# Three fp32r passes in place of f32 products for the eight fixed tiles of the dispatched half

## What was changed

In the eight fixed tiles the up products take the weights' high and low fp32r parts, which the dense half already uses, and a high and a low part of the transposed rows. So each of the four products of 128 columns becomes three passes: high by high, high by low, low by high. ScalarE writes the high part where it wrote the f32 rows; a new VectorE subtraction (`slots_low`), one a tile, writes the low part, and TensorE waits for it. The seven overflow tiles and every down product stay f32.

```diff
+        xsH, xsL = b2x[:, 0:3], b2x[:, 3:6]
@@ ScalarE
-                act.activation(xsT[:, r % 3], bank[3 + r % 2][:, 0:P], ACT.Copy).then_inc(xs_ev, 1)
+                act.activation((xsH if r < E0 else xsT)[:, r % 3], bank[3 + r % 2][:, 0:P], ACT.Copy).then_inc(xs_ev, 1)
@@ TensorE, slots_product
                     pe.wait_ge(xs_ev, r - 1)
+                    pe.wait_ge(xs_lo, min(r - 1, E0))
@@ TensorE, tile_w13
+                if r < E0:
+                    pe.wait_ge(xs_lo, r + 1)
+                    high, low = w13[(r + 1) % E1]
                 for c in range(4):
-                    ins = pe.matmul(bank[r % 3][:, c * P:(c + 1) * P], tile_w(r)[:, c * P:(c + 1) * P], xsT[:, r % 3],
-                                    start=True, stop=True)
+                    dst = bank[r % 3][:, c * P:(c + 1) * P]
+                    if r < E0:
+                        ins = three(dst, high[:, c], low[:, c], xsH[:, r % 3], xsL[:, r % 3])
+                    else:
+                        ins = pe.matmul(dst, tile_w(r)[:, c * P:(c + 1) * P], xsT[:, r % 3], start=True, stop=True)
@@ VectorE
+            def slots_low(r):
+                v.wait_ge(xs_ev, r + 1)
+                v.tensor_tensor(xsL[:, r % 3], bank[3 + r % 2][:, 0:P], xsH[:, r % 3].bitcast(F32),
+                                ALU.subtract).then_inc(xs_lo, 1)
...
             accumulate(FIRST - 2)
+            slots_low(0)
+            slots_low(1)
             tile_gated(0)
+            slots_low(2)
             accumulate(FIRST - 1)
             tile_gated(1)
             for r in range(TILES - 2):
+                if r + 3 < E0:
+                    slots_low(r + 3)
                 tile_gated(r + 2)
                 slots_out(r)
```

More of the change, by code:

```diff
@@ L355, in build @@
         xs_ev = sem("xs_ev")
+        xs_lo = sem("xs_lo")
         ys_st = [sem(f"ys_st{b}") for b in range(Y_BUFS)]
```

## The computation

```python
shared = jax.nn.silu(xt @ sw1) * (xt @ sw3) @ sw2
scores = xt @ gate_w.T
_, idx = jax.lax.top_k(scores + biases, K)              # K = 2 of E = 8 experts
...
h = jax.nn.silu(jnp.einsum('td,edh->eth', xt, w1)) * jnp.einsum('td,edh->eth', xt, w3)   # 128 -> 256
y = jnp.einsum('eth,ehd->etd', h, w2)                    # 256 -> 128
...
out = jnp.einsum('te,etd->td', comb, y) + shared
```

## Baseline

| | |
|---|---|
| median of 3 runs | 201.69 us (201.56 to 203.26) |
| profiled execution | 202.53 us, span 200.8 us |
| TensorE matmul (PE) busy | 186.1 us, 93% of the span |
| TensorE weight load (PEld) busy | 163.5 us, 81% |
| VectorE (DVE) busy | 138.9 us, 69% |
| ScalarE (ACT) busy | 102.1 us, 51% |
| granted TensorE clock, mean | 0.991 of full speed |
| first and last up product of a tile | 151.1 us and 171.3 us |

### Profiler output for the unedited kernel

How to read it: one execution, slowest core, us unless ns; L and a number is a source line. 1 busy time by engine, 2 the same in 40 slices (tenths; PEclk the granted TensorE clock), 3 DMA queues, 4 the chain that set the end, 5 groups by cost and what they waited for, 6 DMA issues and landing times. The chain is left out here.

```text
span 200.8 us, 4159 instructions
## 1 busy us (share of the span) xinstructions
PE 186.1 (93%) x1372; PEld 163.5 (81%) x1372; DVE 138.9 (69%) x505; ACT 102.1 (51%) x312; POOL 100.9 (50%) x127
## 2 busy tenths in 40 slices
PE   5799999899999699899899999999899999899991
PEld 5699798798889479676669798888699999788891
DVE  0268876778969998879799756886754343446575
ACT  2001879678698967985854661233133444132220
POOL 6248797992847385529999620258800000047300
PEclk9999969999999999999999999999999999999999
DMA  5969999600000000000000000039660111112103
GB/s 112 409 271 317 399 371 397 186 0 0 3 0 2 2 3 0 0 0 5 0 3 0 0 3 0 0 92 304 264 196 3 42 50 42 52 28 57 39 0 104
DMA packets 11909, 18.86 MB, mean 94 GB/s; under 512 B 1112, under 2 KB 8176, under 8 KB 11632
## 3 DMA queue, kind: packets, MB, share of 16 engines
q1 hardware_dynamic: 11040, 17.37, 24.5%
q0 software_dynamic: 512, 1.05, 1.7%
q10 hardware_dynamic: 336, 0.17, 0.4%
HBM read 15.58 MB, written 3.01 MB: 93 GB/s over the span
## 5 line engine op out<-in xcount | busy, mean ns | idle before, releaser
L818 ACT ACTIVATE gru<-bank 128x512 f32<-128x512 f32 x20 | 11.9, 597 | 31.0 <-PE bank L857 31.0
L582 POOL TENSOR_TENSOR h<-h,x_all 128x512 f32<-128x512 f32 x15 | 19.2, 1278 | 12.7 <-DVE x_all L1449 9.8
L628 POOL DMA_INDIRECT x_all<-ys,slot x8 | 7.7, 966 | 34.4 <-DMA ys<-w2c 32.2
L1211 PEld LDWEIGHTS bank<-m_w,gru 128*128 128x128 f32 x160 | 19.0, 192 | 1.7 <-issue 1.2
L1211 PE MATMUL bank<-m_w,gru 128*128 128x128 f32 x160 | 19.4, 275 | 0.8 <-DVE h L1561 0.8
L1549 DVE TENSOR_TENSOR gru<-gru,bank 128x512 f32<-128x512 f32 x20 | 13.6, 687 | 8.9 <-PE bank L857 6.0
L506 POOL TENSOR_TENSOR rstd<-ve,expo 128x4 f32<-128x4 f32 x8 | 8.2, 1020 | 22.8 <-DVE ve L1270 22.7
L742 ACT ACTIVATE sqy<-bank 128x128 f32<-128x128 f32 x64 | 16.8, 280 | 5.3 <-PE bank L974 5.3
L1449 DVE SCALAR_TENSOR_TENSOR x_all<-bank,coef,m_gamma 128x128 f32<-128x128 f32 x64 | 18.0, 345 | 0.6
L974 PEld LDWEIGHTS bank<-w2c,x_all 128*128 128x128 f32 x128 | 16.8, 191 | 0.9
L974 PE MATMUL bank<-w2c,x_all 128*128 128x128 f32 x128 | 16.8, 274 | 0.0
(11 more groups left out here) (270 smaller groups left out, 519.7 us busy)
## 6 DMA issues: line engine op xcount, KB each, us to landing
m_w<-in_m_w SPq DMA_DIRECT2D x1, 3456.0 KB, 18.4
x_all<-in_x SPq DMA_DIRECT2D x1, 1536.0 KB, 6.9
x_all<-in_m_w SPq DMA_DIRECT2D x4, 384.0 KB, 5.0
x_all<-in_x SPq DMA_DIRECT2D x1, 1152.0 KB, 8.8
att_w<-in_m_w SPq DMA_DIRECT2D x3, 384.0 KB, 4.9
m_w<-in_m_w SPq DMA_DIRECT2D x2, 512.0 KB, 4.2
xs<-nothing SPq DMA_DIRECT2D x1, 960.0 KB, 20.7
ys<-w2c SPq DMA_DIRECT2D x15, 64.0 KB, 1.5
```

What stands on the lines that cost most here:

```text
L582: g.tensor_tensor(half(h, hf), half(h, hf), uu[:, u % 2], ALU.add).then_inc(added, 1)
L818: act.activation(sa[:, q % 3], bank[q % 3][:], ACT.Silu).then_inc(silu_rdy, 1)
L1211: ins = pe.matmul(y1(u, i)[:, i * D:(i + 1) * D], hid1[:, u % 2, c, i * P:(i + 1) * P], m1_w[:, e, (4 + c) * P:(5 + c) * P], start=c == 0, ...
```

## Timing with the edit

| | before | after |
|---|---|---|
| median of 4 runs | 201.93 us (201.56 to 203.26) | 205.75 us (205.39 to 206.46) |
| profiled execution | 202.53 us, span 200.8 us | 205.56 us, span 203.8 us |
| TensorE matmul (PE) busy | 186.1 us, 1,372 | 189.0 us, 1,404 |
| TensorE weight load (PEld) busy | 163.5 us, 1,372 | 166.7 us, 1,404 |
| VectorE busy | 138.9 us, 505 | 140.3 us, 513 |

The account below looks back on a forecast made before the run. TensorE was taken to bound the tile stage; four more pairs a tile, 0.44 us, made 3.5 us over eight tiles, so 201.7 + 3.5 = 205.2 us. The stated forecast was 205.3 us, range 202.5 to 209 us.

Parts of the forecast that it names:

- The main cause: Fixed tiles' up products: twelve pairs replace eight at about 0.11 us each, 0.44 us more a tile, 3.5 us over eight tiles.
- The load, not the columns, sets the pace: Tile up products: at 128 columns or fewer the weight load sets about 0.11 us a pass, though fp32r streaming needs about 0.06.
- the way to no change: Fixed tiles: faster fp32r weight loads, 0.075 us a pass, would keep the time at 201.7 us; chance of within 1% 0.14.
- the danger upward: Fixed tiles: narrow fp32r passes at 0.22 us each, 2.7 us a tile, 216 us in all; no separate chance given.
- VectorE's subtraction: Tile stage: an estimated 0.3 us like VectorE's copies, with a whole tile of slack, adding nothing.
- All of it reaches the end: Behind the tiles: TensorE is busy to the end and the gather moves along, so all 3.5 us should reach the end.

## Review

### Why the prediction was right

**The main cause.** The change swaps eight pairs of weight load and matmul in each fixed tile for twelve, and at 128 columns a pair costs about 0.11 us whatever its number format. That is 4 x 0.112 = 0.45 us more a tile and 3.6 us over eight tiles; the tile stage grew from 21.76 to 25.37 us, by 3.61 us, and the kernel from 201.93 to 205.75 us. Without the third pass, so with eight fp32r passes a tile and the whole rest of the change kept, the kernel took 202.25 us beside 202.12 us of the kernel before (ratio 0.9991 to 1.004): only the count of pairs was left to explain the loss.

**The load, not the columns, sets the pace.** The prediction read this from eight narrow f32 pairs elsewhere in the kernel, 0.11 us apart, and from one fp32r load that followed another after 0.11 us. It was the step with the least evidence under it. For the fp32r passes it held; for the f32 products it is half of the story. The table has the kernels that differ only in the passes of the fixed tiles:

| passes in the fixed tiles | columns | us from start to start | time |
|---|---|---|---|
| 8 of f32 | 64 | 0.111 | 201.46 (one run) |
| 8 of f32 | 128 | 0.111 | 201.93 |
| 12 of fp32r | 64 | 0.112 | 206.33 where the clock stayed full, about 215 where it fell |
| 12 of fp32r | 128 | 0.112 | 205.75 |
| 12 of fp32r | 256 | 0.119 | 206.45 (one run) |

The Trainium skill (TensorE: Matmul & The Clock Gate, section LDWEIGHTS) states a load time of about P / 1.2 ns, P being the number of weight columns, thus an estimated 107 ns for 128; the spacing of 0.112 us lies 5% above it. The same page of the Trainium skill (section Weight-path perf modes) says that the fast weight load brings "no win fp32". The rows agree for f32, and the fp32r loads, 0.112 us apart, came no closer either.

What the prediction left out is that the 128 columns of an f32 pass take as long as its load. These rows are from the trace of the kernel before:

```profile
72.02 0.11 PEld L986 LDWEIGHTS bank<-ident,comb 128*8 128x8 f32 x2 [0.36 <-issue]
...
72.02 1.05 PE L986 MATMUL bank<-ident,comb 128*8 128x128 f32 x8
...
101.32 0.61 PE L1069 MATMUL bank<-att_w,xT 128*32 128x256 f32 x8
101.75 0.29 PE L1073 MATMUL bank<-other_img,own_img 128*32 128x256 bf16 x4
101.86 0.61 PE L1069 MATMUL bank<-att_w,xT 128*32 128x256 f32 x8
```

The eight f32 passes at 72.02 us have weights of only 8 columns, and still come (1.05 - 0.27) / 7 = 0.111 us apart, 0.27 us being the length of one. In attention four products run side by side on 32 weight columns each: their two f32 passes of 256 columns take 101.75 - 101.32 = 0.43 us, so 0.22 us a pass, and the bf16 pass behind them 0.11 us. An f32 pass thus streams 256 columns in 0.22 us where an fp32r pass took 0.119 us, and 128 columns in an estimated 0.108 us. At 128 columns the f32 products were at both limits at once, and the fp32r passes at that of the load alone. This changes nothing in the sum, as both limits give 0.11 us, but it does for wider products (below).

A rival is a fixed cost of each pair, whatever its load. No run changed the width of the weights to test it. The rows do not fit it: the first two loads of 8 weight columns took 0.11 us together, the longer of them 0.10 us alone, so they started 0.01 us apart, where the first two of 128 columns in a dense unit started 0.11 us apart (172.96 and 173.07 us); and in the kernel after, an up product's first matmul started 0.03 us behind the transpose's (155.38 and 155.41 us).

**A faster fp32r load, the way to no change.** The prediction let a pass cost 0.075 us in that case, so that three would cost as much as one f32 product; the 0.02 us between passes in that price stands in no row. The loads after came 0.112 us apart, so it did not happen.

**Narrow fp32r passes losing their speed, the danger upward.** The prediction put 0.22 us a pass and 216 us on it. At 64 and at 128 columns a pass took 0.112 us, and at 256 columns 0.119 us, where 512 columns in the dense units take 0.233 us: at 256 columns the rate is that of the wide passes, and below it streaming is hidden by the load.

**VectorE's subtraction and the waits cost nothing measurable.** With f32 products put back and the subtraction and waits kept, the kernel took 202.23 us beside 202.12 us (ratio 0.9988 to 1.0043). The subtraction takes 0.28 us, where 0.3 us was estimated, and TensorE issues the transpose a whole tile ahead of its use.

**All of it reaches the end.** TensorE is busy for nine tenths or more of nearly every slice behind the tiles, and from the dense unit behind the tiles to the end both kernels take 27.8 us. The profiled spans differ by 3.0 us and the stage by 3.61 us; the difference is the 0.57 us by which the stage began earlier in that one execution. The medians differ by 3.82 us, the ratio's interval being 2.5 to 4.8 us.

**The sizes.** 0.44 us a tile was forecast, and 1.90 - 1.45 = 0.45 us is what the tiles show. The forecast of 205.3 us was 0.45 us low. Of this, 0.24 us is the median of the kernel before, which rose from 201.69 to 201.93 us with its fourth run. The sum itself gave 205.2 us, and the last 0.1 us of the forecast has no term.

### What to carry to other kernels

Count a matmul stream in pairs of weight load and matmul, and ask for each pair whether its columns outlast its load. Here an f32 product is two pairs and a split fp32r product three, and at 128 columns each pair costs its load of 0.11 us, so the split lost three to two. With wider products the columns decide. At 256 columns three fp32r passes take 3 x 0.119 = 0.36 us, and two f32 passes an estimated 2 x 0.22 = 0.43 us, from the attention rows; at 512 columns it is 3 x 0.233 = 0.70 us against an estimated 0.86 us. By this estimate the same split gains from 256 columns on; no run here compares the two at these widths. To find which of the two sets the pace, change the number of columns alone and look at the distance between starts.

### What the runs showed of the hardware that was not expected

TensorE's clock fell in a stretch in which the engine was never idle in the trace. With three fp32r passes over 64 columns in the fixed tiles the granted clock was 1.00 from 150 to 155 us and 0.50 from 160 to 165 us (2.4 and 1.2 GHz), with 5.00 us of 5.00 counted as busy in both; it came back only behind the last of these tiles, near 176 us. A pass then took 0.21 us instead of 0.112 us, so the pair doubled as a whole, and a load's own record went from 0.19 to 0.33 us. Five executions took 215.81, 214.93, 215.18, 206.33 and 215.16 us, with a mean granted clock of 0.943, 0.951, 0.951, 0.990 and 0.951: the same program can end 9 us apart. With the same loads at the same distance but 128 columns (205.39 to 206.46 us in four runs, mean clock 0.989 to 0.998), and with eight f32 passes over 64 columns (201.46 us in one run, 0.996), no such fall was seen. The Trainium skill (TensorE: Matmul & The Clock Gate, section "What's actually happening") has the two levels, and a monitor of how busy the array has been that chooses between them; the two levels agree with these rows. Why this stretch lost its clock, and why in four executions of five, stays open. For a reader of profiles it means that a full PE row is no promise of a full clock: a kernel that leaves out columns to price them has to be read beside its granted clock, or 9 us of clock are taken for the price of a pass.
